# A four-block graph network on one core: row copies by TensorE, the attribute maximum in the prologue, and a different order of the opening loads

## The diff under test

Row copies: `cell_rows`, its stores and its 49 loads go. VectorE splits the turned cell numbers, still in PSUM, into two float16 parts (`pieces`); for each row r TensorE does two matmuls of 128 columns that spread the row over all partitions, into one of three slots of PSUM bank 6, and `distance` reads the three slots there. `same` gets a layout for that. Rows are made 14 ahead of the claims.

PSUM: bank 6 held the last 125 attribute columns; these go to bank 7 beside the sums. All matmuls into bank 7 but the first accumulate (`start=False`), and ScalarE sets a chunk's 88 columns to zero after it copied them out (`ded_zeroed`).

Attribute maximum: the 14 loads move to GpSimd's queue, with buffers in `FR`, and the 28 reductions to VectorE's program between `stat` 3 and the feature maximum. GpSimd's queue also takes the store of `h_d` (between loads 1 and 2) and the first seven attribute chunks. All this stands ahead of GpSimd's wait for the zeroing.

Tile loop: no LAG; one-hot and attributes of tile t run in iteration t. `VALS` is 14.

Opening: SyncE's zeroing waits for `x` and the raw weights. The turned tiles have 8 slots in `FR`, and ScalarE copies tile t+1 before the product copies of tile t.

The core of the diff:

```diff
-    LAG_C = 6
-    LAG = EC * LAG_C
-    VALS = 6
+    VALS = 14
-    PEAK_SLOT, SCALE_SLOT = 37, 38
+    EARLY = 7
...
-        hT = lambda t: Q[:, XW + (t % 4) * 2 * P:...]
+        hT = lambda t: FR[:, 10440 + (t % 8) * 2 * P:...]
...
             sp.wait_ge(S["zeros"], 1)
+            sp.wait_ge(S["x_in"], 32)
+            sp.wait_ge(S["raw_in"], 16 * 4 * LAYERS)
             for j in range(3 * CELLS // SLAB):
...
-            sp.wait_ge(S["feat_split"], 2 * PIECES)
-            for i in range(PEAK_LOADS):
...
-            for c in range(CH):
-                if c >= 2:
-                    sp.wait_ge(S["attr_lo"], c - 1)
-                else:
-                    sp.wait_ge(S["scale_a_ready"], 1)
+            for c in range(EARLY, CH):
+                sp.wait_ge(S["attr_lo"], c - 1)
...
+            for i in range(2):
+                load_peaks(i)
+            pool.wait_ge(S["stat"], 3)
+            for lo, hi in ((0, K0), (K0, P)):
+                pool.dma_start(by_node(h_d)[lo:hi], Xn[lo:hi]).then_inc(S["h_kept"], 16)
+            for i in range(2, PEAK_LOADS):
+                pool.wait_ge(S["peak_read"], i - 1)
+                load_peaks(i)
+            pool.wait_ge(S["peak_read"], PEAK_LOADS - 1)
+            pool.dma_start(peak_buf[PEAK_LOADS % 2][0:TAIL, 0:EA], ...)
+            pool.wait_ge(S["h_kept"], 32)
+            pool.wait_ge(S["tr_done"], TR_AT["feat", NT - 1])
+            for c in range(EARLY):
+                if c >= 2:
+                    pool.wait_ge(S["attr_lo"], c - 1)
+                pool.dma_start(attr32[c % 2], attr_main[:, EC * c:EC * c + EC, :]).then_inc(early_in[c % 2], 16)
             pool.wait_ge(S["zeroed"], 16 * (3 * CELLS // SLAB))
...
-                act.wait_ge(S["out_done"], OUT_AT["feat", t])
-                act.activation(Bn[0][:, t], outp(t)[:, 0:D], ACT.Copy)...
+                    u = t - 1
+                    keep(u)
+                    act.wait_ge(S["out_done"], OUT_AT["feat", u])
+                    act.activation(Bn[0][:, u], outp(u)[:, 0:D], ACT.Copy)...
...
             def distance(t):
-                if k == 0:
-                    act.wait_ge(rows_in[c % 2], 16 * (c // 2 + 1))
+                act.wait_ge(S["rows_ready"], min(max(t + 2, 3), ET))
...
+                act.activation(apart[t % 2], rows, ACT.Abs, bias=cell_neg[:, t:t + 1]).then_inc(S["abs_done"], 1)
-                if k == 1 and 0 <= c + 1 < CH and c:
-                    load_rows(c + 1)
...
+                act.wait_ge(S["ded_read"], c + 1)
+                act.activation(ded(c)[:, 0:88], ded_s[c % 2], ACT.Copy, scale=0.0).then_inc(S["ded_zeroed"], 1)
...
+            def row(r):
+                b, q = divmod(r, 128)
+                n = min(128, ET - 128 * b)
+                if r >= 3:
+                    pe.wait_ge(S["abs_done"], r - 1)
+                for c, one in enumerate((pick_hi, ident16)):
+                    last = pe.matmul(rows[:, (r % 3) * 128:(r % 3 + 1) * 128], one[0:n, q:q + 1].to_broadcast([n, 128]), pieces[0:n, c, b], ...)
+                last.then_inc(S["rows_ready"], 1)
...
+            for t in range(ET + 1):
+                if t:
+                    u = t - 1
+                    pe.wait_ge(S["w_ready"], t)
+                    if u % EC == 0 and u:
+                        pe.wait_ge(S["ded_read"], u // EC)
+                        pe.wait_ge(S["ded_zeroed"], min(u // EC, CH - 2))
+                    attributes_end(u)
+                    sums(u)
+                if t + AHEAD + 2 < ET:
+                    row(t + AHEAD + 2)
                 if t < ET:
                     claim(t)
-                if t >= LAG:
-                    attributes(t - LAG)
+                    attributes(t)
...
+            attr_low(0)
             earlier(0)
-            for t in range(ET + LAG + EC):
+            for t in range(EC * CH + EC):
-                if LAG <= t < LAG + ET:
-                    one_hot(t - LAG)
+                if t < ET:
+                    one_hot(t)
```

More of the change, by code:

```diff
@@ L632, in _ @@
                 step_equal(t)
-            for t in range(ET + LAG):
+            for t in range(EC * CH + 1):
                 c, k = divmod(t, EC)
@@ L871, in claim @@
                     pe.wait_ge(S["be_ready"], 1)
-                    pe.matmul(d_claim(0), same[0][:, 0, 1], weights[:, 0, 1:2], start=True, stop=True, skip_group_check=True).then_inc(S["claim_done"], 1)
+                    pe.matmul(d_claim(0), pairs(0, 0), weights[:, 0, 1:2], start=True, stop=True, skip_group_check=True).then_inc(S["claim_done"], 1)
                     return
@@ L889, in sums @@
                     pe.wait_ge(S["eq_done"], v + 1)
-                    pe.matmul(d_sum(t), same[v // EC % 3][:, v % EC, 0], weights[:, v, 0:9], start=False, stop=True, skip_group_check=True)
-                pe.matmul(d_before(t), before[c % 2][:, k], w_now[t % 4][:, 0:1], start=True, stop=True, skip_group_check=True).then_inc(S["sum_done"], 1)
+                    pe.matmul(d_sum(t), pairs(v, t), weights[:, v, 0:9], start=False, stop=True, skip_group_check=True)
+                pe.matmul(d_before(t), before[c % 2][:, k], w_now[t % 4][:, 0:1], start=False, stop=True, skip_group_check=True).then_inc(S["sum_done"], 1)
             def attributes(t):
@@ L899, in attributes @@
                 for a, (t0, nt) in zip(attr_acc, RANGES):
[L900 to L911 removed]
+                    pe.matmul(a, own_attr, onehot[t % 3][:, t0:t0 + nt], start=t == 0, stop=t == ET - 1, skip_group_check=True)
@@ new lines, in attributes_end @@
+            def attributes_end(t):
+                c, k = divmod(t, EC)
+                t0, nt = RANGES[-1]
+                pe.matmul(attr_end, attr16[c % 2][:, k].rearrange("p c a -> p (c a)"), onehot[t % 3][:, t0:t0 + nt],
+                          start=False, stop=t == ET - 1, skip_group_check=True).then_inc(S["attr_done"], 1)
+            def row(r):
[4 more added lines that the diff above has]
+                for c, one in enumerate((pick_hi, ident16)):
+                    last = pe.matmul(rows[:, (r % 3) * 128:(r % 3 + 1) * 128], one[0:n, q:q + 1].to_broadcast([n, 128]), pieces[0:n, c, b],
+                                     start=c == 0, stop=c == 1, skip_group_check=True)
+                last.then_inc(S["rows_ready"], 1)
@@ new lines, in _ @@
+            pe.wait_ge(S["pieces_ready"], 1)
+            pe.wait_ge(S["tr_read"], TR_AT["peak_a2"])
+            for r in range(AHEAD + 2):
+                row(r)
+            for t in range(ET + 1):
[9 more added lines that the diff above has]
+                    row(t + AHEAD + 2)
@@ L1211, in _ @@
             link(dve.tensor_tensor(cell_less, cell_f, dump, ALU.subtract))
-            link(dve.tensor_scalar(cell_neg, cell_f, -1.0, None, ALU.mult))
+            link(dve.tensor_scalar(cell_neg, cell_f, -1.0, float(HALF * 4096), ALU.mult, ALU.add))
             link(dve.tensor_scalar(dst_c, dst_c, float(-(N // 2)), None, ALU.add))
@@ L1233, in _ @@
                     link(last)
+            dve.wait_ge(S["cell_ready"], 2)
+            dve.wait_ge(S["masks"], 5)
+            blocks = (slice(0, 128), slice(0, 384)), (slice(0, ET - 384), slice(384, 512))
+            turned_cells, flat_pieces = psum[:, 0, :], pieces.rearrange("p c b n -> p c (b n)")
+            for s in blocks:
+                last = dve.tensor_scalar(upper_half[s], turned_cells[s], 1.0 / 4096, ROUND, ALU.mult, ALU.add)
+            link(last)
+            for s in blocks:
+                last = dve.tensor_scalar(upper_half[s], upper_half[s], ROUND, None, ALU.subtract)
+            link(last)
+            for s in blocks:
+                dve.tensor_scalar(flat_pieces[s[0], 0, s[1]], upper_half[s], float(HALF), None, ALU.subtract)
+                dve.scalar_tensor_tensor(out=flat_pieces[s[0], 1, s[1]], in0=upper_half[s], scalar=-4096.0, in1=turned_cells[s], op0=ALU.mult, op1=ALU.add)
+            dve.tensor_scalar(pick_hi, ident16[:, :], 4096.0, None, ALU.mult).then_inc(S["pieces_ready"], 1)
             dve.wait_ge(S["bias_in"], 16 * 21)
@@ L1278, in _ @@
             dve.wait_ge(S["stat"], 3)
+            for i in range(PEAK_LOADS + 1):
+                dve.wait_ge(peak_in[i % 2], 16 * (i // 2 + 1))
+                n, v = (128, peak_buf[i % 2]) if i < PEAK_LOADS else (TAIL, peak_buf[i % 2][0:TAIL, 0:EA])
+                dve.tensor_reduce(peaks_a[0:n, 0, i:i + 1], v, AX.X, ALU.max)
+                last = dve.tensor_reduce(peaks_a[0:n, 1, i:i + 1], v, AX.X, ALU.min)
+                last.then_inc(S["peak_read"], 1)
+            dve.wait_ge(S["peak_read"], PEAK_LOADS + 1)
+            link(dve.tensor_scalar(peaks_a[:, 1], peaks_a[:, 1], -1.0, None, ALU.mult))
+            dve.tensor_reduce(peak_a, peaks_a, AX.XY, ALU.max).then_inc(S["peak_a_ready"], 1)
             for g in range(PIECES):
```

175 lines of the change are left out of this document (74 added, 101 removed).

## The program it belongs to

```python
h  = batchnorm(x)*gamma + beta
a_in  = segment_sum((h @ W_in  + b_in )[src] * w1[:, None], dst)   # block 0
a_out = segment_sum((h @ W_out + b_out)[dst] * w2[:, None], src)
# gates from (a_in, a_out) and h, then three more blocks:
# block 1: three times  relu(mean over edges of (x[src] + attr @ We.T + be) @ Wl.T + x @ Wr.T)
# blocks 2 and 3: normalised graph convolutions over the same edges; a layer norm after each block
```

## Baseline

| | |
|---|---|
| median of 3 runs | 3229.17 us (3226.44 to 3229.79) |
| the profiled execution's own time | 3224.97 us |
| its span in the trace | 3223.1 us |
| busy: TensorE / VectorE / ScalarE / GpSimd | 2547.6 / 1684.7 / 1255.8 / 822.0 us |
| first indirect transfer into `cell_mat` | at 353.49 us |
| last one-hot's attribute sums copied, first read of `cell_mat` issued | at 1244.21 us |

### Profiler output for the unedited kernel

The page is one execution under the profiler, slowest core; times in us unless marked ns, Lnnn a source line. Parts: engine busy times, 40 slices in busy tenths (PEclk is TensorE's granted clock), DMA queues, the critical chain, the costliest instruction groups (busy, mean ns, idle before and its releaser), DMA issues.

```text
span 3223.1 us, 36451 instructions
## 1 busy us (share of the span) xinstructions
PE 2547.6 (79%) x14593; PEld 1397.2 (43%) x14593; DVE 1684.7 (52%) x1858; ACT 1255.8 (39%) x2535; POOL 822.0 (26%) x611
## 2 busy tenths in 40 slices
PE   0561047777777777889999799998999989999896
PEld 0320023333333333445444444555555665545543
DVE  3442579999999996555555545102122234132314
ACT  0138057677777613666666513001011121111203
POOL 3000467777777752223222200000000000000000
PEclk9795579999999999999999999999999999999897
DMA  9999853333333324777777543323323224333242
GB/s 371 405 386 409 269 110 49 59 58 59 59 59 53 44 17 153 236 245 245 247 237 242 144 124 75 124 72 106 105 81 96 96 78 127 109 111 105 84 148 67
DMA packets 220444, 472.29 MB, mean 147 GB/s; under 512 B 85174, under 2 KB 132942, under 8 KB 220044
## 3 DMA queue, kind: packets, MB, share of 16 engines
q1 hardware_dynamic: 140885, 426.39, 39.1%
q0 software_dynamic: 57360, 0.92, 4.9%
q10 hardware_dynamic: 22023, 42.59, 4.1%
HBM read 319.59 MB, written 150.22 MB: 146 GB/s over the span
## 4 chain that ended last, share of the span: by engine, by line
PE 48%; DMA 13%; POOL 11%; SPq 10%; DVE 8%; issue 6%; ACT 4%; ACTq 0%; DVEq 0%; POOLq 0%
PE psum L1050 25%; POOL cell_mat L515 11%; PE psum L998 11%; DMA cell_mat<-ROW 10%; SPq L356 10%; PE psum L930 6%; ACT Q L664 3%; DVE AR L1342 2%; DVE Q L1407 2%; PE psum L944 2%; DMA Q<-cell_mat 1%; PE psum L1067 1%; ACT Q L655 1%; DMA cell_mat<-SA 1%; PE psum L1077 1%
## 5 line engine op out<-in xcount | busy, mean ns | idle before, releaser
L1050 PE MATMUL psum<-FR 125*128 125x500 f16 (+1 forms) x4200 | 822.3, 355 | 20.8 <-DVE FR L1461 20.8
L515 POOL DMA_INDIRECT cell_mat<-ROW x391 | 622.9, 1593 | 534.7 <-DMA cell_mat<-SA 327.5
L900 PE MATMUL psum<-AR,Q 128*128 128x500 f16 (+1 forms) x2737 | 592.8, 356 | 183.7 <-DVE AR L1342 179.8
L1342 DVE TENSOR_SCALAR AR<-Q,ROW 128x3125 f16<-128x3125 f16 x391 | 721.2, 1900 | 7.0 <-PE psum L900 0.5
L1050 PEld LDWEIGHTS psum<-FR 125*128 125x128 f16 x4200 | 387.7, 98 | 428.9 <-issue 44.3
L900 PEld LDWEIGHTS psum<-AR,Q 128*128 128x128 f16 x2737 | 237.4, 98 | 455.2 <-DVE AR L1342 182.3
L1488 DVE SCALAR_TENSOR_TENSOR Q<-psum,small,ROW 128x1000 f32<-128x1000 f32 (+1 forms) x42 | 48.2, 1147 | 712.6 <-PE psum L1050 712.5
L1407 DVE SCALAR_TENSOR_TENSOR Q<-Q,small 125x1000 f16<-125x1000 f32 (+1 forms) x175 | 251.1, 1438 | 178.7 <-ACT Q L664 178.5
L524 POOL CAST Q<-Q 128x500 f16<-128x500 f32 (+1 forms) x175 | 173.8, 994 | 487.7 <-DMA Q<-cell_mat 472.2
L998 PE MATMUL psum<-wl,Q 128*125 128x256 f32 (+1 forms) x1100 | 286.8, 401 | 5.7 <-ACT Q L721 3.0
L944 PE MATMUL psum<-Q,FR 125*128 125x500 f16 (+1 forms) x1050 | 233.9, 360 | 60.2 <-DVE Q L1407 58.4
(11 more groups left out here) (278 smaller groups left out, 2324.1 us busy)
## 6 DMA issues: line engine op xcount, KB each, us to landing
cell_mat<-SA SPq DMA_DIRECT2D x39, 3000.0 KB, 31.7
Q<-cell_mat SPq DMA_DIRECT2D x150, 750.0 KB, 5.3
FR<-count_mat SPq DMA_DIRECT2D x180, 625.0 KB, 3.8
AR<-cell_rows ACTq DMA_DIRECT2D x47, 640.0 KB, 4.2
count_mat<-Q SPq DMA_DIRECT2D x150, 125.0 KB, 4.9
AR<-in_edge_attr SPq DMA_DIRECT2D x13, 960.0 KB, 4.9
Q<-in_edge_attr SPq DMA_DIRECT2D x48, 256.0 KB, 4.3
cell_mat<-ROW POOLq DMA_INDIRECT x391, 3.1
```

The lines of the kernel that those rows point to most:

```text
L515: pool.indirect_dma_start(out=cell_mat, out_offset=bass.IndirectOffsetOnAxis(ap=at[c % VALS][:, k:k + 1], axis=0), in_=vals[c % VALS][:, k ...
L900: last = pe.matmul(a, own_attr, onehot[t % 3][:, t0:t0 + nt], start=t == 0, stop=t == ET - 1, skip_group_check=True)
L1050: last = pe.matmul(a[:, hh, 0:w], parts[:, c, t, f], slot(m, j)[0:P, i_, :], start=t == 0 and c == 0, stop=t == NT - 1 and c == 1, skip_gr ...
L1342: dve.tensor_scalar(onehot[t % 3], iota16, dst_c[:, t:t + 1], None, ALU.is_equal).then_inc(S["onehot_ready"], 1)
```

## On the chip

The edit saved 2.6% of the run time.

The changed kernel takes 3146.14 us (median, 3144.61 to 3146.6), the kernel before, on the same chip, 3229.48 (3226.44 to 3230.55): ratio 0.9743, 95% interval 0.9726 to 0.9759. The forecast was 3125 us with a range from 3096 to 3165. The profiled execution took 3144.61 us, its span is 3142.8.

What follows compares the result with a forecast made beforehand. The part before cell_mat's first read (1244.21 us), which VectorE ends, was taken as the bound. GpSimd's end at 1139 plus 3 gives 1142; 1142 + 1980.8 + 2 = 3125 us, range 3096 to 3165.

Steps and rivals of the forecast that it cites:

- the two ends would nearly tie: Before the first read of cell_mat: GpSimd ends at 1139 us, VectorE at 1134; 3 us added for their meeting.
- Input order and zeroing: Opening: statistics end at 103 us; the zeroing's later start and extra bytes move GpSimd's first transfer from 353.5 to 391.
- They land at 33: Opening: raw weights, given 16 us without the zeroing beside them, land at 33 us, bounds 27 and 45.
- rival C: Opening: reordered input does nothing, statistics still end at 143 us, loop starts at 342; 3157 us, chance 0.06.
- GpSimd afterwards: Indirect transfers: 391 at 1.906 us, 745 us, bounds 1.85 and 2.078 each; GpSimd ends at 1139 us.
- The prologue: Attribute maximum before the loop: h_d store 56 us, then 6.9 us a load, ending at 246; loop starts at 302.
- Rival A: Prologue: h_d store takes 90 us and a load 8, so the loop starts at 349; 3164 us, chance 0.13.
- Feature tiles: Before the loop: period falls from 3.22 to 2.4 us, tiles end at 165, covered by the maximum, worth nothing itself.
- The loop: Tile loop: VectorE stays at 2.078 us a tile, others hide under it; 812.5 us from 302, VectorE ends at 1134.
- Rival D: Tile loop closes over TensorE, which stalls for ScalarE and needs 2.77 us for seven matmuls; 3388 us, chance 0.04.
- Rival B: Indirect transfers beside one-hots: GpSimd held at VectorE's pace, 2.078 us a tile; 3190 us, chance 0.08.
- The tail: After the first read of cell_mat: untouched 1980.8 us, plus 2 for TensorE's clock staying low a little longer.

Runs made afterwards that it cites:

- run without the wait: Changed kernel, but the zeroing does not wait for x and the raw weights; 3145.83 us, ratio 0.9744 to the kernel before.
- run with row loads: Changed kernel plus one unread 640 KB broadcast load a chunk on ScalarE's queue, row copies staying with TensorE; 3246.93 us, ratio 1.0048 to the kernel before.
- two edits that each measured as nothing: Changed kernel with no wait ahead of the zeroing and the h_d store behind the maximum's loads; together 3134.1 us, ratio 0.9707 to the kernel before.
- run with the parts: Changed kernel with each attribute chunk on SyncE's queue loaded in four parts instead of one 256 KB transfer; 3145.63 us, ratio 0.9745 to the kernel before.

## Afterwards

### Why the prediction was right, and which terms were off

The sign, the mechanism and the later end (GpSimd's) were as forecast; 3146.14 lies in the range and 21 us over the point. That the two ends would nearly tie was not so: VectorE's end was some 26 us ahead. By the profiled executions (3144.61 against 3124.8, the sum before rounding: 19.8 us), the difference falls on four terms:

| term | forecast | measured | difference |
|---|---|---|---|
| first transfer | 391 | 400.26 | +9.3 |
| 390 intervals | 1.906 us, 743.3 | 1.934 us, 754.3 | +11.0 |
| last issue to first read | 7.7 | 3.85 | -3.8 |
| behind the first read | 1982.8 | 3144.61 - 1158.37 = 1986.2 | +3.4 |

The forecast's 7.7 is one interval too many (391 for 390), 3 for a landing and 3 for the meeting of the two ends. The remaining 1.5 us up to the median is the profiled execution's place among the runs.

**Input order and zeroing.** "They land at 33" was mis-sized: the zeroing began at 40.26 (within the bounds of 27 and 45). The working gave the raw weights 16 us. On ScalarE's queue their rows stand one behind the other (start, length of the first and the last):

```profile
12.00 2.20 ACTq L554 DMA_DIRECT2D AR<-in_L_gnn_Wl  x1
...
29.18 4.17 ACTq L557 DMA_DIRECT2D AR<-in_L_gnn_We  x2
```

The issue lasts from 12.00 to 33.35, and the last weight has landed at 40.2, so 28 us in place of 16. All that time the DMA engines were busy, at 139 to 352 GB/s, and from 25.84 on the first two loads of the maximum ran beside the weights; the working had a plain 195 GB/s for them, 6 us for their small pieces and nothing beside them. In the kernel before, the same twelve rows took 38.2 us of issue under the zeroing (17.08 to 55.24). So the length of an issue is no fixed price, and what it would be with the engines free was not measured. From the zeroing's start to the first transfer it was 360 us, with 358 forecast. The statistics ended at 104.3 with 103 forecast, so rival C is out: their order, not their pieces, had held them. The run without the wait shows the other direction, with the statistics back at 143.3.

**GpSimd afterwards.** The interval was taken from 43 intervals behind the last row load, in which one wait in a chunk had gone. Measured over all of it: 1.855 without a wait, and 31 us on top in 390. The 47 landing waits are 35.4 - 47 x 0.30 = 21 of these; longer transfers (mean 1.565 against 1.551) are 5.5, the other pauses about 4. The short stretch of the old kernel's tail had only two landing waits above 0.30 us in 43 intervals (1.56 and 0.67). "About once in a chunk" for the middle of the loop was a misreading too: in the kernel before, GpSimd waited for landings 79 times in 49 chunks, 109.2 us, and the run with row loads cost about twice what its expectation had put on it. The term's bounds (1.85 and 2.078) held it.

**The prologue.** "I take 56" for the `h_d` store was too dear: VectorE waited 30.43 us for the load behind it. The pace of 6.9 us a load was right: pairs came every 13.7 to 15.5 us. So the last reduction ended at 220 and not at 246, and the first one-hot came at 279 instead of 302. It was worth nothing, because GpSimd's end is the later and because VectorE then stands for chunk 7. Rival A with its late start is out by the same reading.

**Feature tiles.** "These tiles end at 165" failed: they end at about 208. The period of 2.4 was near at first (2.15); what the working left out is ScalarE's time to issue the stores of `hT`. In the kernel before and in this one (shortest, median, longest issue in ns):

```profile
L560 ACTq DMA_DIRECT2D hT_d<-Q x25: 365/366/417, 148.6 to 225.9; - x25
```

```profile
L575 ACTq DMA_DIRECT2D hT_d<-FR x25: 373/2682/8262, 105.6 to 206.0; - x25
```

The 25 issues take 87 us instead of 9.3, and behind the seventh they come every 4.75 us. The store also lands after 29.5 us instead of 8.0, which by itself would let eight slots give 3.7 us a tile, but the copies waited only 0.6 us for slots. What makes the issue longer beside the zeroing now, and not before, stays open. The cover that the prediction named, the maximum until 220, hid it all.

**The loop.** 16.63 us from one chunk to the next (306.28 to 322.91, both L1402) against 16.6; the row copies at 0.22 us each were forecast under 0.2; `distance` from PSUM cost nothing that can be seen. The stop for chunk 7 was forecast as binding only before 287; with the earlier start of 279 it bound for 11.9 us. VectorE's end was added up too short: behind the last one-hot stand not the seven transfers of the last chunk alone but eight more of the chunk before, whose values are made in the last chunk's middle. Where VectorE did hold the end, in the run without the wait, it was 28 us from the end of the last one-hot to the first read, with 19 in the forecast. Rival D, a loop that closes over TensorE, didn't come: the clock stayed at 1.00 in the loop, and TensorE stood 120.9 us for the one-hots over the whole of L914.

**Rival B.** With one-hots back to back, a transfer's median is 1.551 us and the stream goes at 1.934, not at VectorE's 2.078. The Trainium skill's page "SBUF — State Buffer", section "Who interferes with whom", has VectorE's and GpSimd's use of their shared port pair exclude each other. Here some 364 transfers ran beside one-hots (400 to 1104 us, 1.934 each), and none of them waited for a whole one-hot of 1.9 us: their median is that of the transfers behind the last one-hot (1.55), and the longest took 2.0 us. The Trainium skill says this of VectorE's two-port modes, and no row here tells which mode the one-hot runs in; so the rows rule out rival B, but do not test that rule.

**The tail.** Forecast was +2 for a longer cold start of TensorE; it is +5.5 against the profile before. The granted clock in the window before it is 0.59 with 4.45 us of TensorE's work in 50, near the lower level (1.2 GHz, 0.50) as in the earlier trace rows. By the span, this part took 1984.4 us in the changed kernel and 1982.8 to 1989.0 in its ten variants, against 1978.9 before. So a part of it is the spread between executions, and the one profile before was itself 4.5 us under its median. Which part is the clock's wasn't separated.

### What to carry to other kernels

Where two engines end a stage within some 30 us of each other, sum both streams to the end of the stage, with everything that still follows an engine's last piece of work, and look which waits the other has. An edit at the start of one engine's stream can be taken back by a later wait of the same engine: 28 us in VectorE's prologue came to 2.5 at its end, because chunk 7 stood behind the zeroing. And an edit that lets only the later end go may make the other one the later: two edits that each measured as nothing brought 12 us together. A load beside a stream of small transfers with only two in flight is priced by the landings it delays (94 us here for 49 loads of 640 KB that no step used), not by its share of the bandwidth. A wait put ahead of a long transfer costs until the last thing it waits for has landed, 28 us for 2 MB of weights here; and when DMA engines are full, look at how long an engine takes to issue, since it does nothing else meanwhile.

### What the runs showed of the hardware

- 640 KB loads to all partitions on another queue (56 GB/s from 500 to 1100 us, against 17 without them) raised the waits for landings of the indirect adds from 35 to 132 us, though the DMA engines were busy for only about a third of that time.
- One `hT_d` store of 125 KB beside the zeroing took ScalarE 0.37 us to issue and landed in 8.0 us in the kernel before; in this one, where the loads of the maximum and `h_d` stand on a third queue, it took 2.7 us to issue (median, up to 8.3) and landed in 29.5. With the `h_d` store behind the maximum's loads it was 3.2 and 30.7, so it isn't that one. With the loads cut to a sixth of their bytes it was 2.8 and 23.0: their bytes have some part in the landing, and hardly any in the issue. The cause stays open.
- Landings of the indirect adds were late at the rhythm of the 16 KB transfers of queue 8 (kind instruction), every 20.3 us: 27 of 29 waits above 0.35 us in the run with the parts, 22 of 30 in the changed kernel, ended 2.3 to 3.2 us after one of them had started.
- The store of `h_d`, 3.2 MB in 3125 pieces, took 21 us without the zeroing and 27 beside it. The raw weights, as many pieces, half of them of 256 bytes, took 56 us there and 28 without it; the number of pieces alone gives neither time.
